# Two post-norm decoder layers on one core: another row order of the score stacks, earlier loads, and one ring of six PSUM banks

**Trace summary.** The page is one execution under the profiler, slowest core; times in us unless marked ns, Lnnn a source line. Parts: engine busy times, 40 slices in busy tenths (PEclk is TensorE's granted clock), DMA queues, the critical chain, the costliest instruction groups (busy, mean ns, idle before and its releaser), DMA issues.

```text
span 1530.8 us, 28622 instructions
## 1 busy us (share of the span) xinstructions
PE 1211.8 (79%) x9850; PEld 862.9 (56%) x9850; DVE 860.9 (56%) x2479; ACT 740.5 (48%) x2210; POOL 587.3 (38%) x640
## 2 busy tenths in 40 slices
PE   3979787787999789988997899878887977563880
PEld 2757565465676567656775666556564655321560
DVE  1446456466677576647744676667675865242014
ACT  1634455355666565556564356655653643211320
POOL 6332212145324523452242465535443554022242
PEclk9999899799999999989998799989987987655895
DMA  7311110111101210121001122211211111411213
GB/s 201 102 54 40 48 40 21 50 52 51 62 31 52 64 54 30 52 73 52 2 16 65 49 55 72 63 49 50 70 43 52 44 47 46 129 43 39 55 43 90
DMA packets 77309, 86.15 MB, mean 56 GB/s; under 512 B 12581, under 2 KB 57812, under 8 KB 77168
## 3 DMA queue, kind: packets, MB, share of 16 engines
q1 hardware_dynamic: 72768, 75.99, 16.6%
q0 software_dynamic: 3104, 7.97, 1.8%
q10 hardware_dynamic: 1296, 0.36, 0.1%
HBM read 47.42 MB, written 19.99 MB: 44 GB/s over the span
## 4 chain that ended last, share of the span: by engine, by line
PE 47%; DVE 16%; DMA 14%; ACT 7%; issue 7%; SPq 6%; POOL 3%; POOLq 0%; ACTq 0%; DVEq 0%
DMA hostS<-parts_d 7%; PE banks L1432 5%; PE banks L1482 4%; PE banks L1496 4%; PE banks L1581 4%; ACT hostX L879 3%; PE banks L1416 3%; PE banks L1567 3%; PE banks L1611 2%; DVE nm L1133 2%; PE banks L1542 2%; PE banks L1459 2%; PE banks L1456 2%; PE banks L1471 2%; DMA hostX<-hostX 2%
## 5 line engine op out<-in xcount | busy, mean ns | idle before, releaser
L762 POOL TENSOR_TENSOR hostX<-hostX,rsum 128x256 f32<-128x256 f32 (+1 forms) x256 | 215.3, 861 | 408.0 <-DVE rsum L1051 383.4
L967 ACT ACTIVATE hostP<-banks 128x512 f32<-128x512 f32 (+1 forms) x384 | 215.4, 567 | 196.0 <-PE banks L1567 134.9
L1133 DVE TENSOR_REDUCE nm<-banks 128x2 f32<-128x512 f32 x256 | 174.0, 685 | 85.2 <-PE banks L1542 83.3
L879 ACT ACTIVATE hostX<-banks,nmax 128x128 f32<-128x128 f32 (+1 forms) x512 | 207.7, 426 | 2.4 <-DVE nmax L1046 2.3
L1542 PE MATMUL banks<-hostS 72*128 72x256 bf16 x512 | 106.8, 294 | 42.9 <-DMA hostS<-parts_d 26.6
L1471 PE MATMUL banks<-ident,hostX 128*128 128x128 f32 x768 | 132.3, 287 | 6.2 <-POOL hostX L762 3.5
L1482 PE MATMUL banks<-hostX 128*64 128x256 f32 (+1 forms) x1024 | 120.4, 359 | 4.0 <-DVE hostX L1065 2.2
L1567 PE MATMUL banks<-hostS 75*128 75x256 bf16 x512 | 107.8, 301 | 16.2 <-DMA hostS<-nmp 8.7
L1581 PE MATMUL banks<-hostP,va 128*32 128x256 f32 (+1 forms) x1536 | 108.2, 404 | 3.4 <-ACT hostP L967 3.4
L879 ACT ACTIVATION_READ_ACCUMULATOR hostX<-banks,nmax 128x1 f32 x512 | 109.8, 214 | 0.0
L860 ACT ACTIVATE hostX<-banks 128x512 f32<-128x512 f32 x64 | 38.1, 597 | 142.2 <-PE banks L1432 142.2
(11 more groups left out here) (291 smaller groups left out, 2674.1 us busy)
## 6 DMA issues: line engine op xcount, KB each, us to landing
hostX<-hostX SPq DMA_DIRECT2D x256, 64.0 KB, 2.0
hostS<-parts_d SPq DMA_DIRECT2D x48, 288.0 KB
hostS<-parts_d SPq DMA_DIRECT2D x144, 96.0 KB
parts_d<-part SPq DMA_DIRECT2D x48, 192.0 KB, 2.3
hostX<-in_m_w SPq DMA_DIRECT2D x16, 256.0 KB, 5.7
slots_d<-hostP POOLq DMA_DIRECT2D x1, 2080.0 KB, 19.3
hostS<-slots_d SPq DMA_DIRECT2D x8, 260.0 KB, 2.8
sums_d<-hostP POOLq DMA_DIRECT2D x1, 2048.0 KB, 23.1
```

What stands on the lines that cost most here:

```text
L762: ins = g.tensor_tensor(out=here, in0=here, op=ALU.mult, in1=rsum[:, p % 2, t].unsqueeze(2).to_broadcast([P, 2, hi - lo]))
L879: ins = a.activation(probs[:, p % NPR, r, lo:hi], xs[:, r, lo:hi], ACT.Exp, bias=nmax[:, p % 2, t, r:r + 1], accum_out=sums[:, p % 2, t, r ...
L967: a.activation(px[:, m % NPX, 0:width], small.bank(key)[:, 0:width], ACT.Exp)\
L1133: ins = v.tensor_reduce(nm[:, n % 2, :, h], s.rearrange("p (t n) -> p t n", t=2), AX.X, ALU.max, negate=True)
```

**Old kernel.**

- Time, median of 3 runs (lowest to highest): 1531.11 us (1528.05 to 1534.57)
- The profiled execution: its own time, its span: 1532.55 us, 1530.8 us
- Busy share of the span: PE, DVE, ACT, POOL: 79%, 56%, 48%, 38%
- Mean granted TensorE clock of the span: 0.879
- PE busy in 0 to 40 us, in 480 to 720 us, in 1320 to 1400 us: 14.37, 213.21, 50.27 us
- Granted clock in the same three stretches: 0.96, 0.95, 0.54
- DMA traffic: 77309 packets, 86.15 MB

**Reference program.**

```python
# x: 8 sequences x 256 tokens x 128, float32; ctx: 8 x 256 x 64
x = layernorm(x + causal_attention(x))            # 16 heads of 64
x = layernorm(x + (causal_attention8(x) + cross_attention8(x, ctx)) @ Wp + bp)   # 16 heads of 8
x = layernorm(x + slot_ffn(x))                    # 64 slots, top 8, a GRU step, slot attention
x = layernorm(x + causal_rope_attention(x))       # 16 heads of 64
x = layernorm(x + cross_attention8(x, ctx) @ Wo)  # 16 heads of 8
x = layernorm(x + moe(x))                         # 8 experts, top 2, capacity 512, ffn 512
```

**Modification.** Six parts. (1) The 72 rows of a stack are ordered (part of q, dim, part of k) instead of (part of k, part of q, dim): q is one transfer in which each source row is repeated three times in a row, and the three k transfers walk the dims outermost and the parts within. (2) A context is loaded when the job before the previous context job is projected, and the first two ahead of the later weights. (3) The constant fills of GpSimd, the scaling of the query weights and the slot terms become steps of the list; the rows of ones are written by VectorE; the fills of `xa` and `xa2` are dropped. (4) The rings of two and of four banks become one ring `G` of six banks, which the experts use too. (5) The sums for the last norm stay in `xb` and aren't taken through DRAM (`kept_d`). (6) `LATE` and the pace of the first units have other values.

```diff
-FIRST_PER_GAP = 0.8
-FIRST_UNITS = 28
+FIRST_PER_GAP = 1.0
+FIRST_UNITS = 20
...
     put("sums", i, "sums", i)
+    if 0 <= i + LOOK < NC:
+        gaps[0].append(("scale", i + LOOK))
     return gaps
...
-LATE = {"PE": {"out": -0.5, "av": 0.5, "xT": 0.5}, "DVE": {"score": 1, "p1": 0.5, "v": 0.5, "rope": -1, "nm": 0.5, "ot": 0.5, "turn0": 0.5, "project": 0.5, "f": 1}, "ACT": {"score": 3, "p2": -0.5, "x1": -0.5, "proj": -0.5, "high": -0.5, "turn1": 1, "mid": 0.5}, "POOL": {"sums": 0.5, "mid": 1}, "SP": {"proj": 1, "nm": 1, "stack": 2}}
+LATE = {"PE": {"out": -1.0, "av": 0.5, "xT": 0.5, "ot": 0.5}, "DVE": {"score": 0.5, "p1": 0.5, "v": 0.5, "rope": -1, "nm": 0.5, "ot": 1.0, "turn0": 0.5, "project": 0.5, "f": 0.5, "sum": -0.5, "norm": 0.5, "m": -0.5}, "ACT": {"score": 2.5, "p2": -0.5, "x1": -0.5, "proj": 0.0, "high": -1.0, "turn1": 1, "mid": 0.0, "f": -0.5}, "POOL": {"sums": 1.0, "mid": 1, "norm": 1}, "SP": {"proj": 1, "nm": 1, "stack": 1.5, "context": 0.5, "store": 1}}
...
+FILLS = ("ones", "va", "half", "seen", "rtwo", "rl", "onesb", "maskT", "earlier", "blank",
+         "mask turned", "order", "numbers", "nowhere", "slots", "sums")
...
-    chains = []
+    chains = [[[("fill", what) for what in FILLS], lambda: now >= 3, -99],
+              [[("ones rows", s) for s in range(2)], lambda: now >= 1, -99],
+              [[("terms", what) for what in ("smean", "c1", "crz")], lambda: now >= GAPS * LOOK + len(FILLS), -99]]
...
-        chain([("piece", n, what) for what in ("load", "project", "high", "mid", "store")], can_load)
+        chain([("piece", n, what) for what in ("project", "high", "mid", "store")], can_load)
...
+        for step in list(steps[first:]):
+            if step[0] == "piece" and step[2] == "project" and JOBS[step[1]][0] != "self":
+                later = [n for n in range(step[1] + 1, len(JOBS)) if JOBS[n][0] != "self"][1:2]
+                for n in later:
+                    put(("context", n))
...
-        small = ring("small", banks[:, 2:4, :], 2)
-        G = ring("general", banks[:, 4:8, :], 4)
+        G = ring("general", banks[:, 2:8, :], 6)
...
-            for name in REST:
-                sync.dma_start(*loads[name]).then_inc(*s_rest.inc("w"))
...
+            def load_context(n):
+
+                o = CTX_JOBS.index(n)
+                if o >= 2:
+                    sync.wait_ge(*G.filled(("pv", CTX_JOBS[o - 2])))
+                sync.dma_start(ctxT[:, o % 2], dram["ctxT"][JOBS[n][1]]).then_inc(*s_ctx[o % 2].inc(n))
...
                 q, k = [t[0:STACK, HL * hh:HL * (hh + 1)] for t in stacks[n % 2]]
-                qd, kd = [parts_d[n % 2][w].rearrange("i (d g h) n -> i d g (h n)", d=DX, g=LOADS)[:, :, hh] for w in range(2)]
-                sync.dma_start(q, qd.unsqueeze(0).to_broadcast([PARTS, PARTS, DX, HL * SEQ]))\
-                    .then_inc(*s_stack[n % 2][hh].inc(n))
-                for j in range(PARTS):
-                    at = PARTS * DX * j
-                    sync.dma_start(k[at:at + PARTS * DX], kd[j].unsqueeze(0).to_broadcast([PARTS, DX, HL * SEQ]))\
+                qd, kd = [parts_d[n % 2][w].rearrange("i (d g h) n -> i d g (h n)", d=DX, g=2)[:, :, hh] for w in range(2)]
+                sync.dma_start(q, qd.rearrange("i d x -> (i d) x").unsqueeze(1)
+                               .to_broadcast([PARTS * DX, PARTS, NH // 2 * SEQ])).then_inc(*s_stack[n % 2][hh].inc(n))
+                for i in range(PARTS):
+                    at = PARTS * DX * i
+                    sync.dma_start(k[at:at + PARTS * DX], kd.rearrange("j d x -> d j x"))\
                         .then_inc(*s_stack[n % 2][hh].inc(n))
...
+            for n in CTX_JOBS[:2]:
+                load_context(n)
+            for name in REST:
+                sync.dma_start(*loads[name]).then_inc(*s_rest.inc("w"))
...
             def first_scores(step):
                 _, n, h = step
-                s = small.take(step)
-                pe.wait_ge(*small.reusable(step))
+                s = G.take(step)
+                pe.wait_ge(*G.reusable(step))
...
-            slot_terms()
-            pe.wait_ge(*s_late.at("c"))
             for step in steps_of("PE"):
                 what = step[0]
-                if what == "proj":
+                if what == "terms":
+                    slot_terms(step[1])
+                elif what == "proj":
                     project(step[1])
```

More of the change, by code:

```diff
@@ L286, in weave @@
             items, ready, last = one
-            lag = {"high": 1, "mid": 1}.get(items[0][-1], STEP_LAG)
+            lag = 1 if items[0][0] == "fill" else {"high": 1, "mid": 1}.get(items[0][-1], STEP_LAG)
             if now < last + lag or (last < 0 and not ready()):
@@ L312, in weave @@
     return list(zip(times, steps))
+CTX_JOBS = [n for n, (k, b) in enumerate(JOBS) if k != "self"]
 def kind(step):
@@ L631, in stack_parts @@
                 if n >= 2:
-                    sync.wait_ge(*small.filled(("p2", n - 2, HL * (hh + 1) - 1)))
+                    sync.wait_ge(*G.filled(("p2", n - 2, HL * (hh + 1) - 1)))
+                if n < 2:
+                    sync.wait_ge(*s_dv.at(("ones rows", n)))
                 q, k = [t[0:STACK, HL * hh:HL * (hh + 1)] for t in stacks[n % 2]]
-                qd, kd = [parts_d[n % 2][w].rearrange("i (d g h) n -> i d g (h n)", d=DX, g=LOADS)[:, :, hh] for w in range(2)]
-                sync.dma_start(q, qd.unsqueeze(0).to_broadcast([PARTS, PARTS, DX, HL * SEQ]))\
-                    .then_inc(*s_stack[n % 2][hh].inc(n))
-                for j in range(PARTS):
-                    at = PARTS * DX * j
-                    sync.dma_start(k[at:at + PARTS * DX], kd[j].unsqueeze(0).to_broadcast([PARTS, DX, HL * SEQ]))\
+                qd, kd = [parts_d[n % 2][w].rearrange("i (d g h) n -> i d g (h n)", d=DX, g=2)[:, :, hh] for w in range(2)]
[4 more added lines that the diff above has]
+                    sync.dma_start(k[at:at + PARTS * DX], kd.rearrange("j d x -> d j x"))\
                         .then_inc(*s_stack[n % 2][hh].inc(n))
+            for n in CTX_JOBS[:2]:
+                load_context(n)
+            for name in REST:
+                sync.dma_start(*loads[name]).then_inc(*s_rest.inc("w"))
             for step in steps_of("SP"):
@@ L647, in _ @@
                     swap_halves(step[1])
[L648 to L652, removed]
+                elif what == "context":
+                    load_context(step[1])
                 elif what == "piece" and step[2] == "store":
@@ L662, in _ @@
                             .then_inc(*s_mrow[n % 2].inc(n))
[L663 to L667, removed]
                 elif what == "out" and step[1:] == ATT[-1]:
@@ L710, in _, with scale_queries @@
             pool.wait_ge(*s_first.at("w"))
-            for c in range(NC):
+            def scale_queries(c):
+                if c == 0:
+                    pool.wait_ge(*s_first.at("w"))
                 g.tensor_scalar(a0_wq[:, c * P:(c + 1) * P], a0_wq[:, c * P:(c + 1) * P], HD ** -0.5, None, ALU.mult)\
                     .then_inc(*s_scaled.inc(c))
-            fills = [(ones, 1.0), (onesb, 1.0), (maskT, 0.0), (earlier, 1.0), (half, -0.5), (xa, 1.0), (xa2, 1.0),
-                     (va, 1.0), (seen, 0.0), (rtwo, FAR), (rl, FAR)]
@@ L716, in _ @@
[L716 to L730, removed]
@@ L738, in _, with fill @@
-            pool.dma_start(sums_d.rearrange("(n p) w -> p n w", p=P),
-                           blank[:, 0:D].unsqueeze(1).to_broadcast([P, TOP * TOKENS // P, D])).then_inc(*s_blank.inc("b"))
+            def fill(what):
+                plain = {"ones": (ones[:], 1.0), "onesb": (onesb[:], 1.0), "maskT": (maskT[:], 0.0),
+                         "earlier": (earlier[:], 1.0), "half": (half[:], -0.5), "va": (va[:], 1.0), "seen": (seen[:], 0.0),
+                         "rtwo": (rtwo[:], FAR), "rl": (rl[:], FAR), "blank": (blank, 0.0)}
+                if what in plain:
+                    g.memset(*plain[what]).then_inc(*s_fill.inc(what))
+                elif what == "mask turned":
+                    pool.wait_ge(*s_fill.at("blank"))
+                    g.affine_select(out=maskT[:], in_=maskT[:], compare_op=ALU.is_ge, fill=MASKED, base=0,
+                                    pattern=[[1, P]], channel_multiplier=-1).then_inc(*s_late.inc(what))
+                elif what == "order":
+                    g.affine_select(out=earlier[:], in_=earlier[:], compare_op=ALU.is_gt, fill=0.0, base=0,
+                                    pattern=[[1, P]], channel_multiplier=-1).then_inc(*s_late.inc(what))
+                elif what == "numbers":
+                    g.iota(base_e[:], pattern=[[0, PT], [CAPACITY, NE]], base=-NOWHERE, channel_multiplier=0,
+                           allow_small_or_imprecise_dtypes=True).then_inc(*s_late.inc(what))
+                    g.iota(from_end[:], pattern=[[0, PT], [-1, NE]], base=NE, channel_multiplier=0,
+                           allow_small_or_imprecise_dtypes=True).then_inc(*s_late.inc(what))
```

(131 more changed lines are left out.)

30 lines of the change are left out of this document (6 added, 24 removed).

**Outcome.** Run time went down by 11.6%.

The changed kernel takes 1353.42 us (median of 4 runs, 1347.99 to 1358.45) against 1531.64 us before (4 runs): a ratio of 0.8837, 95% interval 0.8792 to 0.8882, or 178 us less. The forecast was 1430 us, with a range of 1385 to 1485 us: right in direction, and too small by 77 us.

The account below looks back on a forecast made before the run. Bound by TensorE's fixed order, where one unready item holds all behind it. Stacks 50, contexts 22, fills 15 and clock 20 sum to 107 us, less some 10 for hidden waits: 1430 us predicted, range 1385 to 1485.

Parts of the forecast that it names:

- TensorE's fixed order as the bound: At TensorE's head one unready item holds all behind it; busy 79% of the span, longest waits have four causes, all touched.
- The stacks' slow transfers: TensorE's 15 waits for stacks, 47.0 + 26.6 us: more DMA engines used, 4 us off each, capped, about 50 us.
- The contexts: TensorE's context waits of 26.9 us: nearly all removed by loading two jobs ahead, counted as 22 us.
- The fills: TensorE's 21.7 us wait for the last fill: only the projection's needs now come first, counted as 15 us.
- The clock: Four projection matmuls take 1.81 us behind a stall, 1.06 us otherwise; some 30 stalls shortened, 20 us gained.
- The shifts and the ring: No gain was priced for the shifts per engine, the first units' pace or the one ring; the ring appeared only as a risk.
- The 10 us that the forecast took off for waits that come to the front: Waits on TensorE hidden until now were to appear, taking some 10 us off the summed gain of 107 us.
- The rival, a ring that makes scores wait for other readers: Shared ring: 128 head pairs each losing a 1.71 us ScalarE group, 219 us added, near 1640 us; chance of slower 0.06.

**Why the prediction was right in direction and 77 us short.**

**What the 178 us are.** The time came out below the forecast mainly because the new shifts per engine and the one ring, for which the forecast had no term, took 127 us off, while dropping the load step cost 60. No single part makes the 178 us. From 1532 us, the new row order of the stacks takes 77 us off (1455 with it alone; putting the old order back into the changed kernel costs 84). Loading the contexts ahead takes off 25 more (1430, with every other step in its place; undone in the changed kernel it costs 22). Dropping the load step from the list of steps, which the change does with it, costs 60 (1490). The fills and slot terms in the list and the sums kept in place come to 9 (1481), which the intervals don't set apart from nothing. The new shifts per engine, with the pace of the first units, and the one ring of six banks take off the last 127 (1353): undone one at a time they cost 88 and 41 us. No run has the new shifts with the load step kept, so how much of the 127 us only makes good the 60 is open.

**TensorE's fixed order as the bound: it held.** The forecast took TensorE's waits at the head of its list as what sets the time. TensorE's waits with a named releaser add up to 275 us before and 154 us after, 122 us less, where its idle time fell by 120.5 us; VectorE's busy sum was 861 us before and 863 us after. Of the longest waits the forecast said that the change touches all. One it does not: 26.4 us for the experts' rows before, 26.2 us after.

**The stacks' slow transfers: right, in cause and size.** The forecast read from the DMA view that the stacks arrive on about three of sixteen engines, because the outermost extent of the source is 3, and took 4 us off each of 15 waits, about 50 us. With the row order alone and the same order of instructions, TensorE's wait for the stacks fell from 73.6 to 22.2 us, 51.4 us; a half's landing on the chain of waits took 3.0 to 4.7 us where it had been 8.2 to 9.0. The rate at the last stack went from 72 to 82 GB/s to mostly 130 to 240, and of its 288 packets of 4096 bytes eight or twelve were most often in flight at a time, where it had been three for 15.1 of 16.2 us. The rule in the Trainium skill, "DMA: Bandwidth & Descriptors", section "Why a DMA increments its semaphore by 16 and not by 1", gives 3 engines before, 12 for q and 8 for k after. The traces agree: three packets side by side before, eight and twelve after.

**The contexts: right.** 22 us were counted for loads that TensorE waited 26.9 us for; the runs gave 25 and 22 us. What the forecast didn't see is that the load's step also held a place in every job's chain. Without it each job can start two places sooner, and with the old shifts and rings that cost 60 us (1429.71 to 1489.69), more than the loads won: the waits for VectorE and ScalarE rose from 108.4 to 135.4 us and those for the stacks from 30.1 to 41.5 us. Which of the many moved steps does it was not tried.

**The fills: right at the wait, too high in the end.** The first projection starts at 7.9 us and no longer at 24.2 us, but the first output projection, eight units on, is only 8 us earlier than before. Of the 16.3 us won at the start, 8.4 are lost again until then: 2.5 us for the slot terms, which stood ahead of the first projection and now come behind it, and 4.1 us in new waits for scaled weights, among others. The forecast counted 15 us, as if nothing behind the start took it back; in the time, the fills and slot terms in the list and the sums kept in place measured 9 us, within the noise.

**The clock: the right term, a third of its size.** The forecast added 20 us for matmuls that run at full speed behind shortened stalls: some 30 stalls, at the 0.75 us by which four projection matmuls differ. The row order alone already gave 18.7 us of busy time, and the whole change 64.1 us, at 9850 matmuls in both. The rows show how it works. Five stretches of the kernel before (start and end, length, busy time of PE, PEld, DVE, ACT and POOL with their instructions, granted clock, DMA share, GB/s):

```profile
370.00:375.30 5.30, 4.11 (x29) 2.40 (x27) 1.29 (x5) 2.63 (x11) 0.00 (x0) 1.00 0.29 77
375.30:377.40 2.10, 2.10 (x13) 1.22 (x12) 1.89 (x7) 1.11 (x2) 0.02 (x1) 0.50 0.20 80
377.40:382.30 4.90, 0.04 (x1) 0.00 (x0) 1.02 (x2) 0.00 (x0) 4.82 (x6) 0.50 0.16 64
383.00:384.90 1.90, 1.90 (x7) 1.29 (x7) 1.43 (x5) 0.02 (x1) 0.17 (x1) 0.50 0.23 86
488.40:489.60 1.20, 1.20 (x11) 0.98 (x8) 0.52 (x1) 0.41 (x2) 1.12 (x2) 1.00 0.00 0
```

In the first, TensorE is at 1.00, that is 2.4 GHz, and idle for 1.19 of 5.30 us, 0.90 of them in a wait for a context. From 375.3 us the granted clock is 0.50, 1.2 GHz; this is 2 us before the wait of 4.90 us for a stack begins. It stays at 0.50 through that wait and for the gapless work behind it: this is where four projection matmuls take 1.81 us. In the last row, behind 10 us in which TensorE was busy for 9.44, it is at 1.00, and they take 1.06 us. This agrees with the Trainium skill, "TensorE: Matmul & The Clock Gate", Part 1, by which the clock follows how busy the engine has just been. So waits, short ones too, cost their own length and can bring a slow stretch.

How much can be read from the clock's records in the traces. TensorE spent 229.6 us of its busy time at 1.2 GHz before, in 36 stretches, and 99.4 us after, in 18. If work at 1.2 GHz takes twice as long as at 2.4, the 130 us less are worth 65 us, an estimate that meets the 64.1 us measured. A slow stretch held 6.4 us of work on average and so cost some 3 us, where the forecast counted 0.75 us for a stall: that is the term that it sized wrong. Over the runs, busy time fell by 0.3 us for each microsecond of idle time removed with the row order alone (18.7 for 62.9), by 0.5 with the whole change (64.1 for 120.5), and by 0.8 with the shifts and the ring together (60.4 for 73.5).

**The shifts and the ring: put at nothing, the step that failed.** The forecast's sum has terms for the stacks, the contexts, the fills and the clock. It has none for the new shifts per engine and the pace of the first units, and none for the one ring, which it names only as a possible loss. With shifts, pace and rings put back together the changed kernel took 1480.52 us: 127 us more. These 127 us and the 9 of fills and kept sums, less the 60 that the dropped load step costs, are the 76 us from 1430 to 1353.

The rows of before show what was left out: behind the longest waits stand dozens of rows of VectorE and ScalarE, none above 10.6 us.

```profile
PE banks L1737 <- DMA hostS<-slots_d: 26.4, 3, 20.6
...
PE banks L1542 <- DVE nm L1133: 10.6, 14, 1.7
PE banks L1629 <- DVE alpha L1186: 10.5, 7, 3.1
PE banks L1456 <- ACT hostX L879: 9.7, 14, 2.4
...
PE banks L1542 <- ACT hostP L967: 4.3, 8, 1.0
```

Together TensorE waited 109.7 us for these two engines before and 78.3 us after. With the old shifts and rings put back into the changed kernel it is 135.9 us: 57.6 of the 73.5 us of idle time that shifts and ring take away, to which 60.4 us of busy time come. The 10 us that the forecast took off for waits that come to the front were too few: dropping the load step alone cost 60 us, with these waits up from 108.4 to 135.4 us. The part of the change that had no term more than took them away again.

**The rest of the sum, and luck.** For stacks, contexts and clock the forecast had 50 + 22 + 20 = 92 us, and the row order and the contexts alone measured 102 us together. That these two alone end at 1429.71 us, on the forecast of 1430, is luck in part: the forecast reached that number with 15 us for the fills and 10 us given back.

**The rival, a ring that makes scores wait for other readers: it didn't come.** It priced the one ring at up to 219 us lost. With the two rings put back alone the kernel took 1394.44 us, 41 us more: with two banks for the small scores TensorE stood 13.3 us for VectorE and 10.8 us for ScalarE at one line of the first score pass, which are 1.5 us and nothing that the view lists there with six banks. On balance the shared ring gave the scores more than it made them wait.

Still open: which single shift carries how much of the 88 us, which moved step costs the 60 us, and how much of the one only repairs the other.

**What to carry to other kernels.**

When a transfer's rate is far below another's in the same window, look at the busy share of the DMA engines: here a low share with a steady rate meant that few engines worked, and a reorder of rows that puts a larger extent outermost halved the time of a transfer without touching anything else (a half's landing on the chain of waits went from 8.2 to 9.0 us to 3.0 to 4.7). On an in-order engine with many small waits, add up the waits by class before trusting the four longest: here the table of shifts, with the pace of the first units, was worth 88 us, more than any of them. When pricing a slower clock, count the work of the whole slow stretch and not a few instructions behind the stall. When a step is dropped from a scheduled list, time the drop apart from what replaced it.

**What the runs showed that had not been expected.**

Dropping a step that did nothing on TensorE cost 60 us (1429.71 to 1489.69 us), because the places of nearly all others moved with it. And the clock gave back up to 0.8 us of busy time for each microsecond of idle time that went: with the old shifts and rings TensorE was busy 1208.1 us for the matmuls that the changed kernel does in 1147.7 us.
